# Routing moved ahead inside the shared-expert stage of a graph layer with a mixture of experts

**Trace summary.** The page is one execution under the profiler, slowest core; times in us unless marked ns, Lnnn a source line. Parts: engine busy times, 40 slices in busy tenths (PEclk is TensorE's granted clock), DMA queues, the critical chain, the costliest instruction groups (busy, mean ns, idle before and its releaser), DMA issues.

```text
span 850.4 us, 15563 instructions
## 1 busy us (share of the span) xinstructions
PE 750.2 (88%) x3719; PEld 598.0 (70%) x3720; DVE 647.5 (76%) x1402; ACT 526.9 (62%) x905; POOL 300.0 (35%) x206
## 2 busy tenths in 40 slices
PE   3699999988957999379999999999999999999970
PEld 2477767876746777267777888877888878888750
DVE  7899996888877999457978686688876787777920
ACT  6888863655341331147877677678776786768830
POOL 1000000000000000226757575658665665766530
PEclk9699999999998999679999999999999999999995
DMA  9200029000161000147999998899997999898726
GB/s 317 97 0 1 1 34 240 25 25 26 38 275 63 37 25 25 47 168 215 324 332 347 315 294 248 227 325 301 331 280 228 274 346 309 254 316 256 194 36 125
DMA packets 56398, 155.65 MB, mean 183 GB/s; under 512 B 12957, under 2 KB 13085, under 8 KB 55520
## 3 DMA queue, kind: packets, MB, share of 16 engines
q1 hardware_dynamic: 34336, 118.14, 38.0%
q0 software_dynamic: 22016, 37.00, 21.1%
HBM read 141.39 MB, written 35.30 MB: 208 GB/s over the span
## 4 chain that ended last, share of the span: by engine, by line
PE 61%; DVE 19%; issue 7%; DMA 5%; ACT 3%; DVEq 2%; POOLq 1%; ACTq 1%; POOL 0%
PE ps L773 37%; PE ps L599 9%; PE ps L622 5%; PE ps L558 4%; DVE w_lo L1545 4%; DMA xs<-beta 3%; PE ps L766 3%; DVE st L1324 2%; PE ps L786 1%; ACT w_hi L1021 1%; DMA xn<-t_rows,tokidx 1%; DVEq L99 1%; DVE xs L1351 1%; DVE zone L1348 1%; PE ps L587 1%
## 5 line engine op out<-in xcount | busy, mean ns | idle before, releaser
L475 POOL DMA_INDIRECT xn<-t_rows,tokidx x91 | 134.1, 1474 | 285.2 <-issue 256.9
L1545 DVE TENSOR_TENSOR w_lo<-wbufs,w_hi 128x1024 fp32r<-128x1024 f32 x192 | 228.9, 1220 | 7.5 <-issue 3.2
L1021 ACT ACTIVATE w_hi<-wbufs 128x1024 fp32r<-128x1024 f32 x192 | 190.3, 1075 | 0.0
L773 PE MATMUL ps<-w_hi,xt_hi 128*128 128x512 f32 x364 | 149.5, 411 | 10.9 <-DVE w_lo L1545 10.3
L773 PE MATMUL ps<-w_hi,xt_lo 128*128 128x512 f32 x364 | 143.0, 393 | 0.0
L773 PE MATMUL ps<-w_lo,xt_hi 128*128 128x512 f32 x364 | 142.7, 392 | 0.0
L479 POOL DMA_INDIRECT out<-t_t,tokidx x49 | 88.2, 1799 | 68.1 <-ACT t_t L1042 44.6
L1551 DVE TENSOR_TENSOR xt_lo<-ps,xt_hi 128x512 fp32r<-128x512 f32 x91 | 62.0, 688 | 60.9 <-ACT xt_hi L1026 60.7
L1042 ACT ACTIVATE t_t<-ps,kept 128x512 f32<-128x512 f32 x91 | 62.7, 689 | 64.8 <-PE ps L773 64.3
L479 POOL DMA_INDIRECT odd_sums<-t_t,tokidx x42 | 70.6, 1682 | 60.0 <-issue 43.2
L773 PEld LDWEIGHTS ps<-w_hi,xt_hi 128*128 128x128 f32 x364 | 68.9, 189 | 29.8 <-DVE w_lo L1545 13.5
(11 more groups left out here) (229 smaller groups left out, 1372.3 us busy)
## 6 DMA issues: line engine op xcount, KB each, us to landing
wbufs<-expert_w SPq DMA_DIRECT2D x64, 1536.0 KB, 9.9
odd_sums<-zrows SPq DMA_DIRECT2D x10, 256.0 KB
xs<-beta POOLq DMA_DIRECT2D x1, 2560.0 KB, 27.8
t_rows<-zone SPq DMA_DIRECT2D x10, 256.0 KB, 2.0
out<-xs SPq DMA_DIRECT2D x10, 256.0 KB, 2.0
out<-odd_sums POOLq DMA_DIRECT2D x1, 2560.0 KB, 15.3
xs<-x SPq DMA_DIRECT2D x1, 2304.0 KB
zone<-shared_gu SPq DMA_DIRECT2D x1, 2048.0 KB, 11.6
```

The lines of the kernel that those rows point to most:

```text
L475: g.indirect_dma_start(gx[h][e % U], None, t_dram, listed(e, h), bounds_check=N - 1, oob_is_err=False).then_inc(done, 16)
L773: m = T.matmul(ps[:, bank, :], a[i][:, c, :], b[j][:, column + c * D:column + (c + 1) * D], start=(c == 0 and p == 0), stop=(c == chunks - ...
L1021: A.activation(w_hi[s % 2][:, cols], wbuf[s][:, cols], ACT.Copy).then_inc(e_wh, 1)
L1545: V.tensor_tensor(w_lo[s % 2][:, cols], wbuf[s][:, cols], w_hi[s % 2][:, cols].bitcast(F32), ALU.subtract).then_inc(e_wd if part == 2 else ...
```

**Old kernel.**

- median of 3 runs: 850.32 us (849.39 to 852.17)
- profiled execution: 852.16 us, span 850.4 us
- TensorE busy: 750.2 us, 88%
- VectorE busy: 647.5 us, 76%
- ScalarE busy: 526.9 us, 62%
- GpSimd busy: 300.0 us, 35%
- granted TensorE clock, mean: 0.954

**Computes.**

```python
x = x + gnn(layernorm(x), src, dst, ...)        # 20,000 edges, mean over neighbours, two 512x512 projections, norm
x = x + ffn(layernorm(x)[None], ...)[0]

def ffn(x):                                     # E=64 experts, K=6, F=256, SH=2 shared experts, capacity 234 here
    logits = x @ router_w.T + bias
    shared = sum_s(silu(x @ sg_s.T) * (x @ su_s.T) @ sd_s.T) / 2
    p, i = top_k(softmax(logits), 6);  p = p / (sum(p) + 1e-9)
    # tokens of each expert in order, at most the capacity
    sparse = sum over experts of gate * (silu(xe @ wg.T) * (xe @ wu.T)) @ wd.T, scattered back to tokens
    return shared + sparse
```

**Patch.** The shared stage is written out tile by tile, with three routing slots per step, so that routing runs at one and a half tiles per step and its last table is multiplied in the step of tile 8. Lists and ranks are made there. GpSimd issues the first four gathers as soon as the lists are there and reads the ranks after that. The projection down of the last tile is put among the first experts' transposes. ScalarE makes the low half of the table's one-hot rows, and the halved shared output. The rows without it are stored into `out` early, and the halved shared output into `odd_sums`, whose zeroing falls away.

```diff
 # TensorE
+            def route(q):
+                if q == 0 or (q % 2 and 1 <= q // 2 < NT):
+                    prefix(q // 2)
+                if q >= 4 and q % 2 == 0 and q // 2 - 2 < NT:
+                    table(q // 2 - 2)
...
-            with pe.Fori(1, NT // 2) as i:
-                shared(i * 2, 0)
-                shared(i * 2 + 1, 1)
+            for w in range(2, NT):
+                q = 3 * (w - 1)
+                gate_(w, w % 2)
+                route(q)
+                if w == NT - 1:
+                    pe.wait_ge(s_rank, 1)
+                    ranks.first_loads(U - 2, U - 1)
+                hidden_T(w - 1)
+                up_(w, w % 2)
+                route(q + 1)
...
+                down(w - 1)
+                if w == NT - 2:
+                    T.matmul(ps[:, 5, 0:P], zero_h[:, :], zero_h[:, :], start=False, stop=True,
+                             skip_group_check=True).then_inc(s_tab, 1)
...
+                else:
+                    route(q + 2)
             hidden_T(NT - 1)
-            down(NT - 1)
-            table(NT - 1)
...
                 if first:
+                    pe.wait_ge(s_silu, NT)
                     rows_T_both(0, 0, 1, r[U - 1], r[U])
+                    down(NT - 1)
                     rows_T_both(1, 1, 1, r[U], r[U + 1])
 # ScalarE
+            def base(w):
+                act.wait_ge(s_dw, w + 1)
+                if w == 0:
+                    act.wait_ge(s_xst, 16 * NT)
+                A.activation(flat(xs[:, w:w + 1, :]), ps[:, 3, :], ACT.Copy, scale=1.0 / SH).then_inc(s_base, 1)
+            def table_low(w):
...
+                for k in range(TOPK):
+                    m = A.activation(dist6[:, k, :], iota_h[:, 0:P], ACT.Abs, scale=-1.0, bias=lo[:, w, k:k + 1])
...
+                A.activation(flat(hot_lo[:, :, :]), flat(dist6[:, :, :]), ACT.Relu, scale=minus1_f[:, w:w + 1],
+                             bias=tok1_f[:, w:w + 1]).then_inc(s_hll, 1)
...
+            for w in range(2, NT):
+                q = 3 * (w - 1)
+                base(w - 2)
+                route(q)
+                hidden_T(w - 1)
+                silu(w)
+                route(q + 1)
+                if w + 2 < NT:
+                    stage(w + 2, w % 2)
+                route(q + 2)
 # VectorE
+            hidden(0)
+            router(NT - 2)
+            choose(0)
+            stage_low(2, 0)
+            hidden_low(0)
+            router(NT - 1)
+            place(0)
+            table_high(0)
+            hidden(1)
+            own.restart()
+            for w in range(2, NT):
+                q = 3 * (w - 1)
+                for s in (q, q + 1, q + 2):
+                    if s == q and w + 1 < NT:
+                        stage_low(w + 1, (w + 1) % 2)
+                    if s == q + 2:
+                        hidden(w)
+                    if s % 2 and s // 2 < NT:
+                        choose(s // 2)
+                    elif s % 2 == 0 and s // 2 - 1 < NT:
+                        place(s // 2 - 1)
+                    if s == q + 1:
+                        hidden_low(w - 1)
+                    if s % 2 == 0 and s // 2 - 1 < NT:
+                        table_high(s // 2 - 1)
+                        own.restart()
+                    if s == 2 * NT + 1:
+                        tokens_counted()
+                        gates_of()
+                    if s == 2 * NT + 3:
+                        tokens_listed()
 # GpSimd
-            pool.wait_ge(s_rank, 1)
...
+            for e in range(U):
+                gather(e, 0, e_gx[e])
+            pool.wait_ge(s_rank, 1)
             r = {e: rank_of(e) for e in range(-1, U)}
             for e in range(U):
-                gather_both(e, r[e - 1], r[e])
+                gather_second(e, r[e - 1], r[e])
```

More of the change, by code:

```diff
@@ L94, in __init__ @@
         self.kept = [eng.alloc_register(name=f"rank_{j}") for j in range(high - low + 1)]
+        self.r = {}
     def read(self, j):
@@ L99, in read, with first_loads @@
             self.r[j] = self.eng.value_load(self.rank[0:1, bass.ds(at, 1)], min_val=0, max_val=E)
+    def first_loads(self, *js):
+        self.i = 0
+        for j in js:
+            self.read(j)
     def begin(self, i, first):
+        if first:
+            return self.r
         self.i, self.r = i, {}
@@ L158, in gnn_moe @@
         w_lo = [sb(f"w_lo{b}", [P, WCOL], F32R) for b in range(2)]
+        sb("early_rest", [P, EARLY_REST], F32)
+        sil = [sb(f"sil{h}", [P, F], F32) for h in range(2)]
+        hh = [sb(f"hh{h}", [P, F], F32) for h in range(2)]
         xt = [[[sb(f"xt_{part}{h}_{b}", [P, DC, P], F32R) for b in range(2)] for h in range(2)] for part in ("hi", "lo")]
         ht = [[sb(f"ht_{part}{h}", [P, FC, P], F32R) for h in range(2)] for part in ("hi", "lo")]
-        sil = [sb(f"sil{h}", [P, F], F32) for h in range(2)]
-        hh = [sb(f"hh{h}", [P, F], F32) for h in range(2)]
-        sb("early_rest", [P, EARLY_REST], F32)
         iota_h = sb("iota_h", [P, COLS], F16)
@@ L176, in gnn_moe @@
         tok1_f = sb("tok1_f", [P, NT], F32)
+        minus1_f = sb("minus1_f", [P, NT], F32)
         dump_f = sb("dump_f", [P, 1], F32)
@@ L257, in gnn_moe @@
         tw = place_over(D)
+        dist6 = h0.bitcast(F16)[:, 0:TOPK * P].rearrange("p (k m) -> p k m", k=TOPK)
         st1 = sb("st1", [P, 16], F32)
@@ L273, in gnn_moe @@
         half = sb("half", [P, TOPK], F32)
-        lo = sb("lo", [P, TOPK], F32)
+        lo = sb("lo", [P, NT, TOPK], F32)
         hi = sb("hi", [P, TOPK], F32)
@@ L290, in gnn_moe @@
         xflat = xn[:, :, :].rearrange("p w n -> p (w n)")
-        gx = [[xflat[:, (U * h + s) * TW:(U * h + s + 1) * TW] for s in range(U)] for h in range(2)]
+        gx = [[xflat[:, D + (U * h + s) * TW:D + (U * h + s + 1) * TW] for s in range(U)] for h in range(2)]
         yb = [[t_t[:, U * h + s, :] for s in range(U)] for h in range(2)]
@@ L341, in gnn_moe @@
         s_bst, s_bst2 = sem("base_stored"), sem("last_base_stored")
-        s_hl, s_tab, s_cnt = sem("table_hot"), sem("table_added"), sem("tokens_counted")
+        s_pl, s_d6, s_hll = sem("places_known"), sem("place_distances"), sem("table_low_hot")
+        s_hl, s_tab, s_cnt = sem("table_high_hot"), sem("table_added"), sem("tokens_counted")
         s_rank, s_tok = sem("rank_known"), sem("tokens_listed")
@@ L363, in gnn_moe @@
         e_free = sem("y_buffers_free")
-        s_zero = sem("odd_sums_zeroed")
+        s_xst = sem("rows_stored")
         s_all = sem("odd_sums_added")
@@ L386, in _ @@
             sp.dma_start(out[NPAD:ROWS, :], zrows[0:ROWS - NPAD, 0:D]).then_inc(s_rest, 16)
-            for w in range(NT):
-                sp.dma_start(odd_out[w * P:(w + 1) * P, :], zrows[:, 0:D]).then_inc(s_zero, 16)
-            sp.dma_start(odd_out[NPAD:ROWS, :], zrows[0:ROWS - NPAD, 0:D]).then_inc(s_zero, 16)
             sp.wait_ge(s_gd, 1)
@@ L395, in _ @@
             sp.dma_start(wsd[:, :, :], shared_down).then_inc(s_dn, 16)
-            with sp.Fori(0, NT) as w:
+            for w in range(NT):
                 sp.wait_ge(s_t, w + 1)
-                sp.dma_start(t_dram[bass.ds(w * P, P), 0:D], tw).then_inc(s_tst, 16)
+                sp.dma_start(t_dram[w * P:(w + 1) * P, 0:D], tw).then_inc(s_tst, 16)
+                sp.dma_start(out[w * P:(w + 1) * P, :], xs[:, w, :]).then_inc(s_xst, 16)
             sp.wait_ge(s_ag, NT)
@@ L403, in _, with store_base @@
                 sp.dma_start(wbuf[s], expert_w[s], max_dma_last_dim=WPART * 4).then_inc(e_w[s], 16)
+            def store_base(w, done):
+                sp.wait_ge(s_base, w + 1)
+                sp.dma_start(odd_out[w * P:(w + 1) * P, :], xs[:, w, :]).then_inc(done, 16)
+            for w in range(NT - 4):
+                store_base(w, s_bst)
             sp.wait_ge(s_gate, 1)
             sp.dma_start(t_dram[0:NPAD, D:TW].rearrange("(w p) e -> p w e", p=P), gates[:, :, :]).then_inc(s_gst, 16)
[L408 to L415, removed]
+            for w in range(NT - 4, NT):
+                store_base(w, s_bst if w < NT - 2 else s_bst2)
             with sp.Fori(0, E // U - 1) as i:
@@ L480, in add, with gather_second @@
                                      compute_op=ALU.add).then_inc(e_sc[e % 2], 16)
-            def gather_both(e, r0, r1):
-                gather(e, 0, e_gx[e % U])
+            def gather_second(e, r0, r1):
                 with pool.If(r1 > r0):
@@ L505, in rank_of @@
                 return pool.value_load(rank[0:1, U + e:U + e + 1], min_val=0, max_val=E)
+            for e in range(U):
+                gather(e, 0, e_gx[e])
+            pool.wait_ge(s_rank, 1)
             r = {e: rank_of(e) for e in range(-1, U)}
             for e in range(U):
-                gather_both(e, r[e - 1], r[e])
+                gather_second(e, r[e - 1], r[e])
+            pool.wait_ge(s_xst, 16 * NT)
             pool.wait_ge(s_bst, 16 * (NT - 2))
             pool.wait_ge(s_bst2, 32)
-            pool.wait_ge(s_zero, 16 * (NT + 1))
```

(170 more changed lines are left out.)

**Predicted.** The prediction took TensorE's idle stretches at the head and end of the shared-expert stage as the limit: 24 us at the joint plus 5 at the head, 29 us off, expert loop unchanged, giving 821 us, between 810 and 833.

**Outcome.** The kernel now needs 3.0% less time.

| | before | after |
|---|---|---|
| median | 851.25 us (849.39 to 852.27, 4 runs) | 826.5 us (825.51 to 828.27, 4 runs) |
| ratio | | 0.9702, 95% interval 0.9675 to 0.9729 |
| profiled execution | 852.16 us, span 850.4 us | 825.51 us, span 823.8 us |
| TensorE busy | 750.2 us, 88% | 744.3 us, 90% |
| VectorE busy | 647.5 us | 626.6 us |

The kernel became 3.0% faster, about 25 us (0.0298 x 851.25). The expert loop has no part in it: from the start of its unbroken stream of matmuls to the end of the span pass 850.4 - 374.94 = 475.5 us before and 823.8 - 348.96 = 474.8 us after. All but 0.6 us of the difference of the spans lies ahead of that stream, whose start moved by 26.0 us.

What follows compares the result with a forecast made beforehand.

Steps and rivals of the forecast that it cites:

- The joint: Stage's end to the experts' unbroken stream: 37.4 us held about 9 us of work; 24 us gained, 4 us left for waits.
- The cover by the last tile's matmuls: At the stage's end: lists one tile early let the last tile's 9 us of matmuls cover the first gathers' landing.
- The step's pace: Steps of the shared stage: VectorE's work stays nearly the same, 8.4 us per step against 8.3 of each 9.07 us.
- the strongest counter-case: In the stage, TensorE waits in order at every routing piece: 4 us more per step over eight, 853 us; chance slower 0.03.
- The head: From the second up block's end, 23.9 us for about 10 of work: 5 of 14 us gained, as VectorE stays loaded.
- its term for the lists: At the stage's end: lists one tile early, with gathers behind them and the last projection among the transposes, gain 24 us.

**Why the prediction was right in sum and wrong in its parts.**

**The main cause.** The kernel fell from 851.25 to 826.5 us, and the largest part, as far as the runs tell, comes from the head of the shared stage: VectorE now makes the first tile's low hidden part ahead of router, placing and table, without the gates and the low table rows in its way, so that TensorE no longer stands 9.39 us in front of the first projection down. With that head loaded as before and all else changed the kernel took 836.88 us, 11.5 us more (differences are taken between ratios to the kernel before, timed beside each, and turned into us with 851.25). The lists made one tile early are the second part: with routing back at one tile per step and the lists after the last tile it took 834.45 us, 7.9 us more. The intervals of these two times overlap; the traces give 11.4 us of delay at tile 8's projection for the one and 8.3 us net for the other. With both taken back it took 845.89 us, 20.2 us more, so the two add; 5.2 us remain for smaller parts, most of them between the last tile and the experts.

**The sum.** 821 us were predicted, in a range of 810 to 833, and 826.5 were measured; 29 us were expected off the end and about 25 came.

**The joint, 24 us expected.** The joint is the stretch from the end of the stage's matmuls to the experts' unbroken stream, where the early lists were to win 24 us. From tile 8's projection down to the experts' stream the traces show 37.5 us before and 16.6 us after, 20.9 us gained. The term was too large, and the chain had been misread: the twelve matmuls that end at 337.57 us before were taken for a projection down, and they are the up block of the last tile. Tile 8's projection starts there, at 337.48 us, so about 2.8 us of work had been counted as wait, which is nearly all of the 3.1 us missed. Of what was gained 3.5 us are the clock: the last projection and the first expert's block took 4.61 and 4.72 us before, 3.05 and 2.77 us after.

**The cover by the last tile's matmuls.** The gathers were to land under these matmuls, and that was to pay for the early lists. It pays less than said: with the first gathers held back by 8.5 us, until the last tile's hidden part was turned, the kernel took 829.42 us, 2.6 us more and within the intervals, and the trace shows 3.8 us. What the early lists take off the path is the serial chain behind the last tile (placing, table, lists, ranks, landing): 32.2 us from tile 8's projection to the stream with late lists, 16.6 us with early ones.

**The step's pace, expected unchanged.** 8.4 us of VectorE's work per step against 8.3 was the sum, and it was taken to say that the pace would hold. The work did stay nearly the same (8.7 us per step before, 8.9 after), but it wasn't the limit. At one and a half tiles of routing per step the steps of tiles 2 to 6 grew from 9.40 to 10.8 us while VectorE's busy share fell from 0.92 to 0.83. TensorE takes the counting matmuls in order and stands about 0.8 us in front of two of every three until the choice is there (5.0 us in six waits, 1.8 us in two at one tile per step), and VectorE stands 0.8 to 0.9 us at each tile until TensorE has freed the one-hot rows (6.9 us in eight waits, 0.9 us in one at one tile per step). Over four steps, 5.7 us longer in all, TensorE's gaps are 3.8 us and its own added work 1.8 us. TensorE waiting in order for each routing piece had been named as the strongest counter-case, at 4 us per step; it came at 1.4, and it cost 7.8 us of the lead. The 9.07 us step it started from was too short besides: the stretch of eight steps that it divided ended with one of 6.85 us.

**The head, 5 of 14 us expected, since VectorE "stays loaded".** The head is the wait in front of the first projection down and the slow matmuls behind it. At the end of the stage the kernel after leads by 5.1 us, which agrees by luck, for another reason. The head won 12.9 us by tile 1's projection and nothing later absorbed it: with the head loaded as before, tile 8's projection came 11.4 us later. What ate the lead was the denser routing, a cost of the early lists. So the forecast's term for the head was too small and its term for the lists too large: 5 and 24 us expected, 11.5 and 7.9 us when each was taken back alone. That the two errors nearly met was luck.

**The clock's share at the head.** Before, TensorE stood 9.39 us and its next twelve matmuls took 5.49 us, where twelve had taken 2.81 us ahead of the wait: the low one of its two levels, 1.2 GHz, with a granted clock of 0.80 from 250 to 275 us. After the change the same window shows 1.00, though just ahead of it, from 246 to 250 us, the profiled execution still had 0.66, where three other runs with the new head had 1.00. The Trainium skill, "TensorE: Matmul & The Clock Gate", Part 1, says that the throttled state is the default and that activity releases it; the rows of 2.81 and 5.49 us agree. So this wait cost its length and the slower matmuls behind it.

**What to carry to other kernels.**

When work is moved ahead to shorten a joint, price what it does to the steps that now carry it: the lists made one tile early won 15.6 us at the joint and paid 7.3 us back in longer steps. A busy share below full is no proof of room on an engine that feeds another in order and waits for it in turn; count the hand-overs per step, in both directions. And before a sum is built on a chain of waits, name every block in it by what it reads (`wd_hi` is the projection down, `wsg_hi` the gate or up block), since blocks of equal length on one line look alike.

**What the runs showed of the hardware that was not expected.**

ScalarE's function changes stood in the path at one place. Going from Sqrt to Silu and back brings a table load each time, the copy between them none. Before, the load for the last tile's second root ran from 235.49 us, ahead of the need; after the change this root comes behind a copy that waits for TensorE, and the load behind the copy. The timeline of ScalarE in the kernel after:

```profile
234.62 1.28 ACT L1001 ACT_TABLE_LOAD   x1
235.91 0.60 ACT L1001 ACTIVATE sg<-ps 128x512 f32<-128x512 f32 x1
237.91 0.63 ACT L967 ACTIVATE tt_hi<-t_t 128x512 fp32r<-128x512 f32 x1 [1.39 <-PE ps L609]
238.56 1.28 ACT L961 ACT_TABLE_LOAD   x1
239.85 0.20 ACT L961 ACTIVATE st<-st 128x1 f32<-128x1 f32 x1
```

VectorE stood 1.94 us for that root, where it had stood 0.27 before, and the last tile's normalised rows began at 240.92 us instead of 238.20; about 1.0 of these 2.7 us was there before the root. The Trainium skill, "ScalarE: Activation LUTs", section "What ACT_TABLE_LOAD costs", gives 1283 ns for the load, the same as these rows. Putting the root ahead of the copy wasn't tried. The other surprise is the price of registers: the five ranks that VectorE reads at the joint, with six semaphores that it raises behind them, hold it for 3.3 us (332.99 to 336.28), in front of the work that TensorE waits for.
